# Reordering the start, the maxima and the mixed-head attention of a six-stage perceiver kernel

## The edit

In stage A the row scales and the validity arithmetic move from VectorE to GpSimd, where a power of -1 takes the place of the reciprocal. The last unit is selected by VectorE alone, out of the exponentials of all scores. The context is loaded in blocks of 112 and 12 partitions. The transforms of the convolution kernel move behind the gather of batch 1, cut into parts, with one copy out for both halves; both sets of film bias rows come ahead of the gather, the values of the context are made for both batch rows at once, and two key steps change places. The load of the feed-forward weights moves behind the stacking of the first keys. In stage E the first 16 maxima are taken two banks at a time and the second half's queries come after them. In stage F the queries aren't padded, the products run per head, the values come first, and GpSimd scales six of the eight blocks. Products with no use run in two norms or waits.

```diff
@@ stage A, TensorE: order behind key step 12
             gather(0)
+            pe_key(pe, mm, 13)
             gathered_turn(0)
+            pe_key(pe, mm, 14)
+            pe_key_low(pe, mm, 14)
             turn_powers(2)
             turn_powers(3)
-            mean(2)
             lag_products(0)
             lag_products(1)
-            pe_key(pe, mm, 13)
-            context_values(0)
-            kernel_dft(pe, mm, 0)
+            mean(2)
             film_rows(pe, mm, 0)
-            pe_key_low(pe, mm, 13)
-            kernel_dft(pe, mm, 1)
             mean(3)
+            film_rows(pe, mm, 1)
             gather(1)
+            kernel_dft(pe, mm, 0, 0, 2)
             gathered_turn(1)
-            context_values(1)
+            kernel_dft(pe, mm, 0, 2, 4)
+            context_values()
+            kernel_dft(pe, mm, 0, 4, 6)
@@ stage B, TensorE
             film(0)
-            film_rows(pe, mm, 1)
-            pe.wait_ge(S["kfreq"], 2)
+            kernel_dft(pe, mm, 0, 6, LB)
+            kernel_dft(pe, mm, 1, 0, LB)
...
-            pe_key(pe, mm, 14)
             pe_key(pe, mm, 15)
+            pe_fill(pe, mm, 1)
             pe_key(pe, mm, 16)
@@ stage A, VectorE: the last selection
+            def chosen_last(js):
+                q = (UNITS - 1) % 2
+                v.scalar_tensor_tensor(rest[q][:, js], rest[q][:, js], LOW, scores[q][:, js], ALU.is_equal, ALU.mult
+                                       ).then_inc(S["probs_last"], 1)
...
-            row_scale(r)
-            dve.wait_ge(S["exps"], r + 1)
-            v.tensor_tensor(rest[r % 2][:, 0:LAST_CUT], scores[r % 2][:, 0:LAST_CUT], rest[r % 2][:, 0:LAST_CUT], ALU.subtract
-                            ).then_inc(S["probs_last"], 1)
+            dve.wait_ge(S["topk"], UNITS)
+            dve.wait_ge(S["exps"], UNITS)
+            chosen_last(slice(0, LAST_CUT))
+            row_scale(UNITS - 1)
+            chosen_last(slice(LAST_CUT, J))
@@ stage A, GpSimd
+            def row_scale(r):
+                q, b, hp = r % 2, r // 2, r % 2
+                pool.wait_ge(S["zsum"], r + 1)
+                own.step(g.tensor_tensor(rowst[:, q, 2:3], rowst[:, q, 1:2], minus_one, ALU.pow))
+                g.tensor_scalar(rowdiag[b][hp], twice_eye, rowst[:, q, 2:3], qmask[:, b:b + 1], ALU.mult, ALU.mult
+                                ).then_inc(S["rowdiag"], 1)
             def prob(r):
+                row_scale(r)
                 pool.wait_ge(S["exps"], r + 1)
                 g.tensor_tensor(rest[r % 2], scores[r % 2], rest[r % 2], ALU.subtract).then_inc(S["probs"], 1)
@@ loads
-                load(ctxN[0:EC, 0:NJ - 1, :], ins["ctx"][b, 0:(NJ - 1) * EC, :].rearrange("(c p) d -> p c d", p=EC), "ctxN_in")
-                load(ctxN[0:keys_of(NJ - 1), NJ - 1, :], ins["ctx"][b, (NJ - 1) * EC:J, :], "ctxN_in")
+                whole, rest_ = ins["ctx"][b, 0:(NJ - 1) * EC, :].rearrange("(c p) d -> p c d", p=EC), ins["ctx"][b, (NJ - 1) * EC:J, :]
+                for ps in (slice(0, EVEN), slice(EVEN, EC)):
+                    load(ctxN[ps, 0:NJ - 1, :], whole[ps], "ctxN_in")
+                for ps in (slice(0, EVEN), slice(EVEN, keys_of(NJ - 1))):
+                    load(ctxN[ps, NJ - 1, :], rest_[ps], "ctxN_in")
...
-            sp.wait_ge(S["kfreq"], 2)
-            load(wB2_all, ins["wB2"], "wB2_in")
             sp.wait_ge(S["cx_psum"], 2)
             stack(0)
+            sp.wait_ge(S["kfreq"], 1)
+            load(wB2_all, ins["wB2"], "wB2_in")
@@ stage E
+            def max_pair(s, n):
+                g, w = s * NM + n, MAXED[0][1]
+                dve.wait_ge(S["E_s_psum"], g + 2)
+                v.tensor_reduce(emx[s % 2][:, n // len(PIECES), n % len(PIECES):n % len(PIECES) + 2],
+                                PS[:, piece_bank(s, n):piece_bank(s, n) + 2, 0:w], AXX, ALU.max, negate=True
+                                ).then_inc(S["E_max"], 2)
...
                 scores_piece(0, n)
-                if n == 3:
-                    queries(1)
+            queries(1)
             maxima_rows(0)
+            pe.wait_ge(S["values"], IN_QUERIES + 1)
+            idle_products(mm, 6, 2)
@@ stage F, TensorE
-                    i_ = mm(PS[0:KEYS, 2 * w + c // 4, (c % 4) * P:(c % 4 + 1) * P], fk[:, c, w, :],
-                            fqz[:, c, w].rearrange("p i h -> p (i h)"), start=True, stop=True)
+                    for h in range(2):
+                        hs = slice(h * AD, (h + 1) * AD)
+                        i_ = mm(PS[0:KEYS, 2 * w + h, c * T:(c + 1) * T], fk[hs, c, w, :], fq[hs, c, w, :],
+                                start=True, stop=True)
...
             for h in range(2):
-                pe.wait_ge(S["F_exp"], h + 1)
-                i_ = mm2(PS[:, 4 + h, :], xs, [wF["tv"][:, k, h * 512:(h + 1) * 512] for k in range(2)])
+                i_ = mm2(PS[:, h, :], xs, [wF["tv"][:, k, h * 512:(h + 1) * 512] for k in range(2)])
...
             for w in range(B):
+                pe.wait_ge(S["F_early"], w + 1)
+                pe.wait_ge(S["F_late"], B)
+                turned_mix(w, range(LATE))
+            for w in range(B):
                 pe.wait_ge(S["F_p"], w + 1)
+                turned_mix(w, range(LATE, 8))
@@ stage F, GpSimd
+                pool.wait_ge(S["F_exp"], w + 1)
+                own.step(g.tensor_tensor(fst[w][:, 24:24 + LATE], fst[w][:, 16:16 + LATE], small[:, 64:64 + LATE], ALU.pow))
+                g.tensor_tensor(fd[w][:, 0:LATE, :], fd[w][:, 0:LATE, :],
+                                fst[w][:, 24:24 + LATE].unsqueeze(2).to_broadcast([P, LATE, KEYS]), ALU.mult
+                                ).then_inc(S["F_early"], 1)
@@ stage G, TensorE
             mm(o, ones[0:1, :], row_of["b2_1"], start=True, stop=False)
+            idle_products(mm, 2, 6)
```

More of the change, by code:

```diff
@@ L297, in perceiver @@
         fk = z.take(8, 2, KEYS)
-        fqz = z.take(8, 2, T, 2)
+        fq = z.take(8, 2, T)
         z = Arena(Z, z_free)
@@ L379, in rstd, with idle_products @@
             g.tensor_tensor(bn[:, 9:10], bn[:, 8:9], mhalf[:], ALU.pow).then_inc(S["ln_rstd"], 1)
+        def idle_products(mm, bk, n):
+            for _ in range(n):
+                mm(PS[:, bk, 0:P], ones[:], ones[:], start=True, stop=True)
         def pe_turn(pe, bk, x):
@@ L471, in perceiver, with kernel_dft, kfreq_out @@
         UNITS = 2 * B
[L473 to L485, removed]
+        def kernel_dft(pe, mm, n, first_, last_):
+            if first_ == 0:
+                pe.wait_ge(S["lagprod"], n + 1)
+                pe.wait_ge(S["kdft_in"], 16)
+                pe.wait_ge(S["meanT"], 4)
+            o = PS[:, 5, n * P:(n + 1) * P]
+            for a in range(first_, last_):
+                mm(o, kdft[:, a, :], lagprod[:, 8 * n:8 * n + 8, a, :], start=a == 0, stop=False, skip_group_check=True)
+            if last_ == LB:
+                mm(o, kdft[0:1, 0, :], row_of["D_skip"][:, n * P:(n + 1) * P], start=False, stop=True, skip_group_check=True
+                   ).then_inc(S["kfreq_psum"], 1)
+        def kfreq_out(act):
+            act.wait_ge(S["kfreq_psum"], 2)
+            cp(kfreq[:], PS[:, 5, 0:D]).then_inc(S["kfreq"], 1)
         SCORE_BANK = (0, 4, 0, 0)
@@ L703, in exps_all @@
                 act.wait_ge(S["top8"], r + 1)
-                nc.scalar.activation(scores[r % 2], scores[r % 2], ACT.Exp, bias=rowst[:, r % 2, 0:1])
+                i_ = nc.scalar.activation(scores[r % 2], scores[r % 2], ACT.Exp, bias=rowst[:, r % 2, 0:1])
+                if r == UNITS - 1:
+                    i_.then_inc(S["exps"], 1)
             def exps_rest(r):
@@ L710, in exps_rest @@
                                      accum_out=rowst[:, q, 1:2]).then_inc(S["zsum"], 1)
-                for js in (slice(0, J),) if r < UNITS - 1 else (slice(0, LAST_CUT), slice(LAST_CUT, J)):
-                    nc.scalar.activation(rest[q][:, js], rest[q][:, js], ACT.Exp, bias=rowst[:, q, 0:1]
-                                         ).then_inc(S["exps"], 1)
+                if r < UNITS - 1:
+                    nc.scalar.activation(rest[q], rest[q], ACT.Exp, bias=rowst[:, q, 0:1]).then_inc(S["exps"], 1)
             def mean_out(b):
@@ L746, in act_A @@
             copy(1)
+            act.wait_ge(S["valid"], 2)
+            cp(valid, PS[:, 5, 448:448 + B]).then_inc(S["valid"], 1)
+            for n in range(3):
+                act_key(act, n)
             exps_rest(0)
-            for n in range(7):
+            for n in range(3, 7):
                 act_key(act, n)
@@ L766, in act_A @@
             gather_out(0)
+            act_key(act, 13)
             cx_out(0)
             exps_all(3)
+            act_key(act, 14)
+            act_key_low(act, 14)
             powers_turned(2)
@@ L864, in topk @@
                     src = rest[q]
-                    if i == 0 and r >= 1:
-                        row_scale(r - 1)
                 last.then_inc(S["topk"], 1)
[L869 to L882, removed]
-                topk(r)
-            r = UNITS - 1
```

(80 more changed lines are left out.)

116 lines of the change are left out of this document (55 added, 61 removed).

## What the kernel has to compute

```python
x = x + _L0_xattn_ref(_layernorm(x), ctx_768, ...)   # stages A and B of the kernel
x = x + _L0_attn_ref(_layernorm(x), ...)             # C
x = x + _L0_ffn_ref(_layernorm(x), ...)              # D
x = x + _L1_xattn_ref(_layernorm(x), ctx_768, ...)   # E: softmax over 1601 keys, 16 heads
x = x + _L1_attn_ref(_layernorm(x), ...)             # F
x = x + _L1_ffn_ref(_layernorm(x), ...)              # G
# A and B
scores = einsum('bthd,bghd->bhtg', Q, K) / sqrt(DH)                    # 4 heads
topv, topi = top_k(scores, 32); attn = scatter(softmax(topv), topi)
c_t = einsum('btg,bgd->btd', attn.mean(axis=1), x_vision @ Wv)
x = layernorm(x_text); scale, shift = split(c_t @ W_film_in + b_film_in)
y = s4d(x * (1 + mod_gate * scale) + mod_gate * shift)                 # irfft(rfft(x) * rfft(K)) + x * D_skip
xt = x_text + film_out(y); xt = xt + ffn(layernorm(xt)); return layernorm(xt)
# F
k, v = concat(mem_k, k), concat(mem_v, v)                              # 16 + 64 keys
dots = einsum('bhij,hk->bkij', einsum('bhid,bhjd->bhij', q, k) * SCALE, pre_proj)
dots = keep_top_64(causal(dots)); attn = softmax(dots)
attn = einsum('bhij,hk->bkij', attn, post_proj)
return einsum('bhij,bhjd->bhid', attn, v) @ Wo + bo
```

## Where the time went without the edit

| | us |
|---|---|
| median of 3 runs | 319.17 (315.80 to 322.76) |
| profiled execution, its own time | 322.85 |
| its span, slowest core (core 3) | 321.0 |
| spans of the other cores | 301.7 to 318.6 |
| TensorE busy on core 3 | 282.9 (88%) |
| VectorE, ScalarE, GpSimd busy | 176.1, 127.0, 77.7 |
| mean granted TensorE clock, core 3 (cores 0 to 7) | 0.846 (0.846 to 0.939) |
| chain that ended last | TensorE 62%, VectorE 16%, DMA 8%, issue 6%, ScalarE 5% |

### Its profile

One profiled execution on the slowest core, in us unless ns is written; L12 is line 12 of the kernel. 1 busy time (PEld: TensorE's weight loads), 2 busy tenths in 40 slices (PEclk: granted clock), 3 DMA queues, 4 the chain that ended last, 5 costly groups with the idle time before them and its releaser, 6 DMA issues.

```text
span 321.0 us, 6555 instructions; the slowest of 8 cores (301.7 to 321.0 us)
## 1 busy us (share of the span) xinstructions
PE 282.9 (88%) x2779; PEld 203.8 (63%) x2779; DVE 176.1 (55%) x368; ACT 127.0 (40%) x245; POOL 77.7 (24%) x125
## 2 busy tenths in 40 slices
PE   7899499887968998999999999599999979968793
PEld 7454255557856466877789875366666839727582
DVE  4999999999810131136245338876777130492103
ACT  4254457684521023433421033245555803266030
POOL 2869993995610001020000120200000000000000
PEclk9999699999986568888888888668889999979768
DMA  6962181002269944976030097200000024000000
GB/s 156 248 194 73 43 299 47 1 0 57 66 231 293 202 75 91 196 253 290 2 99 2 0 349 263 35 2 5 2 5 2 6 63 200 0 2 0 0 2 17
DMA packets 11769, 31.07 MB, mean 97 GB/s; under 512 B 3637, under 2 KB 7737, under 8 KB 10715
## 3 DMA queue, kind: packets, MB, share of 16 engines
q1 hardware_dynamic: 11444, 30.37, 32.6%
q10 hardware_dynamic: 296, 0.28, 0.3%
HBM read 25.38 MB, written 0.13 MB: 79 GB/s over the span
## 4 chain that ended last, share of the span: by engine, by line
PE 62%; DVE 16%; DMA 8%; issue 6%; ACT 5%; POOL 1%; POOLq 0%; SPq 0%; DVEq 0%
DMA z_region<-in_ctx 7%; PE PS L1421 5%; PE PS L1950 5%; PE PS L1471 5%; PE PS L1951 4%; PE PS L459 4%; PE PS L1449 4%; PE PS L460 4%; PE PS L412 3%; PE PS L413 3%; DVE z_region L858 2%; ACT z_region L347 2%; PE PS L1025 2%; PE PS L579 2%; DVE z_region L855 2%
## 5 line engine op out<-in xcount | busy, mean ns | idle before, releaser
L379 POOL TENSOR_TENSOR bn<-bn,mhalf 128x1 f32<-128x1 f32 x10 | 6.2, 620 | 181.8 <-DVE bn L361 181.8
L347 ACT ACTIVATE z_region<-PS 128x256 f32<-128x256 f32 (+11 forms) x42 | 24.2, 620 | 52.7 <-PE PS L383 19.7
L1623 DVE TENSOR_REDUCE keys_region<-PS 128x1 f32<-128x401 f32 (+1 forms) x64 | 34.1, 571 | 11.2 <-PE PS L1421 10.8
L1579 ACT ACTIVATE keys_region<-PS 124x1024 f32<-124x1024 f32 (+1 forms) x28 | 26.7, 962 | 21.7 <-PE PS L1449 21.4
L347 ACT ACTIVATE keys_region<-PS 128x400 bf16<-128x400 f32 (+8 forms) x48 | 21.5, 482 | 25.9 <-PE PS L413 14.2
L858 DVE MATCH_REPLACE8 z_region<-z_region 128x1601 f32<-128x1601 f32 x16 | 29.0, 1811 | 0.0
L855 DVE MAX8 z_region<-z_region 128x8 f32<-128x1601 f32 x15 | 27.4, 1825 | 0.3
L347 ACT ACTIVATE values_region<-PS 124x256 f32<-124x256 f32 (+2 forms) x28 | 12.0, 429 | 37.6 <-PE PS L460 33.2
L1421 PE MATMUL PS<-z_region,keys_region 97*64 97x400 bf16 (+1 forms) x128 | 24.2, 410 | 0.8 <-DVE keys_region L1623 0.7
L1449 PE MATMUL PS<-keys_region,z_region 100*64 100x128 bf16 (+2 forms) x416 | 22.0, 243 | 1.3 <-ACT keys_region L347 1.2
L1449 PEld LDWEIGHTS PS<-keys_region,z_region 100*64 100x64 bf16 (+2 forms) x416 | 17.6, 123 | 5.9 <-ACT keys_region L347 2.0
(11 more groups left out here) (326 smaller groups left out, 535.7 us busy)
## 6 DMA issues: line engine op xcount, KB each, us to landing
z_region<-keys_region SPq DMA_DIRECT2D x24, 200.1 KB, 5.3
w_region<-in_wD SPq DMA_DIRECT2D x1, 4008.0 KB, 14.2
w_region<-in_wF SPq DMA_DIRECT2D x1, 3072.0 KB, 11.6
z_region<-in_ctx SPq DMA_DIRECT2D x2, 1116.0 KB
w_region<-in_wB SPq DMA_DIRECT2D x1, 2048.0 KB, 16.0
values_region<-in_wG SPq DMA_DIRECT2D x1, 2048.0 KB, 7.6
w_region<-in_wB SPq DMA_DIRECT2D x1, 1792.0 KB
z_region<-in_wC SPq DMA_DIRECT2D x1, 1412.0 KB, 13.4
```

Of the source, the lines that this page charges most:

```text
L347: return nc.scalar.activation(o, i, ACT.Copy, scale=scale)
L1579: nc.scalar.activation(eP[g % RING][0:r, 0:n, :], PS[0:r, 2 * (g % 2):2 * (g % 2) + n, :], ACT.Exp).then_inc(S["E_p"], 1)
L1623: v.tensor_reduce(emx[s % 2][:, n // len(PIECES), n % len(PIECES):n % len(PIECES) + 1], PS[:, piece_bank(s, n), 0:js[1] - js[0]], AXX, ALU ...
```

## On the chip

The edit saved 8.4% of the run time.

| | before | changed |
|---|---|---|
| median on the first chip, us | 321.77 (315.80 to 326.39, 10 runs) | 306.53 (296.56 to 316.86, 9 runs) |
| ratio of comparable runs, 95% interval | | 0.9156 (0.9026 to 0.9286) |
| profiled execution, its own time, us | 322.85 | 316.86 |
| its span, slowest core, us | 321.0 (core 3) | 315.1 (core 6) |
| spans of the other cores, us | 301.7 to 318.6 | 296.4 to 314.9 |

The change is faster by 8.4% (7.1 to 9.7%), where 319.17 to 306.0, 4.1%, was forecast. The ratio leaves out executions in which cores were held at a lower clock, six of the nine of the changed kernel. The other three took 296.56 to 297.86 us, and the kernel before had no run under 315.80 us on this chip; lowest against lowest the two give 0.939. On a second chip the ratio is 0.9495 (0.9326 to 0.9664).

The account below looks back on a forecast made before the run. TensorE was taken to bound the kernel almost throughout (88% busy), though waiting or at a lower clock where the change acts. Gains of about 5, 1, 4 and 2 us: 319 less 12 or 13 gives 306 us, range 299 to 313.

Parts of the forecast that it names:

- The first two stages: Stages up to the gather of batch 1: transforms moved, context load respread, exponential pass dropped; net gain about 5 us.
- The transforms and the wait for the context: Ahead of batch 1's gather: 6.8 us of transforms and averaging plus a 2.61 us context wait, at most 9.4 us off.
- GpSimd's extra work: First two stages: GpSimd takes over row scales and validity arithmetic, giving back perhaps 2 to 3 us by later powers.
- The strongest way to the other side: GpSimd delays the powers and feed-forward weights arrive late: 5 us lost, other gains gone, 321 us; slower had chance 0.04.
- The last cross-attention: Queries no longer part the maxima and pairs save fixed cost on eight reductions; later queries take some back: 1 us gain.
- Mixed heads: Mixed-head attention: early values and GpSimd scaling start four copies some 3 us sooner, half-depth products save a little: 4 us.
- the last stage: Last stage, at granted clock 0.74: idle products during the norm should win back some 2 us.

## Afterwards

### Why the gain was larger than forecast

The forecast was 306.0 us from 319.17, a gain of 4.1%. The measured median was 306.53 us, and that it falls on the forecast is chance: the kernel before stood at 321.77 us beside it, and comparable runs, of 296.56 to 297.86 us, give 8.4% (ratio 0.9156, 0.9026 to 0.9286). On a second chip the same two kernels gave 0.9495 (0.9326 to 0.9664), 310 to 294 us, about 16 us or 5%. Of these the traces account, stage by stage, for 14.4 us on one core, against a forecast sum of 12 to 13. The rest of the first ratio goes together with the clock of the kernel before on the first chip: four of its cores were granted 0.81 of the clock or less from about 84 to 245 us in the profiled execution, and they spanned 310.6 to 321.0 us where the two cores that were never at 0.81 spanned 301.7 and 305.0. The changed kernel had cores at 0.81 in its profiled execution there, too. What made the two kernels differ by more on that chip than on the second wasn't tried, and stays open.

**Main cause.** The time came out of two waits of TensorE at the start of the kernel: for the copies of the key pieces, which stood on ScalarE behind exponentials that had to wait for the top 32 of the first unit, and for the context, which was loaded in blocks of 124 partitions. Both had stretches at half clock behind them. With the exponentials alone put back ahead of the first key pieces on ScalarE (a move that the diff above leaves out), the kernel took 302.99 us (0.9808 of the kernel before on the same chip); with the context alone loaded in blocks of 124 partitions again, 303.76 us (0.9864); with the mixed heads alone as before, 299.88 us (0.9705). The whole change took 294.28 us on another chip (0.9495). Core 6 on both sides (before on the first chip, changed on the second), at full clock or half but never at 0.81, us:

| stretch | before | changed | that part undone, over the cores |
|---|---|---|---|
| first key matmul to gather of batch 0 | 41.0 | 35.0 | 39.0 to 44.4 (exponentials first) |
| gather of batch 0 to end of gather of batch 1 | 28.5 | 21.9 | 28.4 to 31.2 (blocks of 124) |
| from there to the norm's turn in stage B | 20.1 | 17.7 | |
| feed-forward of stage B | 15.2 | 19.5 | 14.4 (weights loaded early) |
| stages C and D | 39.9 | 39.7 | |
| stage E | 74.4 | 75.6 | 73.2 to 75.3 (maxima, queries as before) |
| stage F | 38.5 | 35.1 | 38.5 to 40.2, cores not at 0.81 (mixed heads and the norm ahead as before) |
| stage G | 15.2 | 13.6 | 13.6 to 15.3, cores not at 0.81 (no idle products) |
| span | 301.7 | 287.3 | |

Point by point:

- The first two stages were to gain about 5 us net. This is the step that failed: the term was mis-sized. The four rows of the table from the first key matmul to the feed-forward give 6.0 + 6.6 + 2.4 - 4.3 = 10.7 us on this core. What was left out was the key pieces, 6.0 us: ScalarE waited 6.58 us for the top 32 of the first unit with the copies of the key pieces behind that wait, so TensorE idled 4.58 us and then ran pairs of key matmuls in 1.54 us instead of 0.84. The forecast read this stretch only from the last average on, and took no account of what the changed order on ScalarE released.
- The transforms and the wait for the context were to bring at most 9.4 us. This was nearly reached (6.6 + 2.4 = 9.0), though the bound was taken from idle time and moved work and the gain came in part another way: the load was three times as fast (204 GB/s against 67), so there was no wait, and no half clock after the gather, where the kernel before had it on this core from 101 to 111 us. The transforms themselves stayed on TensorE's path, as forecast. With the slow load put back, their move bought nothing: TensorE waited 6.48 us for the context.
- GpSimd's extra work was expected to cost 2 to 3 us through later powers. No such wait shows: the longest of TensorE in the stretch ahead of the gather, 1.33 us, is for a copy of ScalarE's.
- The strongest way to the other side, late weights for the feed-forward of stage B, did happen: a wait of 3.34 us and half clock behind it, 19.4 to 20.5 us instead of 14.4. It cost some 5 us, but out of a larger gain. With these weights loaded ahead of the stacked keys the kernel took 291.58 us (0.9434).
- The last cross-attention was to gain 1 us and lost 1 to 5 instead (75.6 to 78.1 us against 73.4 to 74.5 on cores not at 0.81 before). Taking the maxima in pairs gained little at full clock: up to the transposed maxima 15.3 us instead of 15.5, with waits of VectorE of 0.42 and 0.52 us where one of 0.71 had been. On three cores TensorE fell to half clock there; the waits were 1.82 and 1.80 us and the stretch took 18.3. The second half's queries came 2.1 us late on every core, and from the transposed maxima to the first product with the values it took 9.1 to 9.6 us instead of 7.6. With maxima and queries as before, the stage took 73.2 to 75.3.
- Mixed heads, 4 us, and the last stage, 2 us, held in the main: 3.4 and 1.6 on this core. Undone, the first costs 3.4 to 5.1 us, the norm ahead of it included, and the second 1.6 on two of four cores and nothing on the other two.
- So the errors partly cancel: 5.7 us more than forecast in the first two stages, about 2 us less in the last cross-attention and 1 less behind it, 14.4 us on this core. Of the slowest core more can come off, since before the change the first key stretch took 38.3 to 44.4 us, one core with another, and 34.1 to 35.4 after it.

On the clock: behind the waits of 4.58 us for the key pieces, 6.48 for the slow load and 3.34 for the late weights the rows show a granted clock of 0.50 (a window of 6.3 us in the kernel before, behind the 4.58 us wait, is 0.50 throughout), the lower of TensorE's two levels, 1.2 and 2.4 GHz. The Trainium skill, "TensorE: Matmul & The Clock Gate", Part 1, says that the clock falls to the lower level when the engine idles and comes back with work; the trace agrees, with 1.54 us after the wait for what took 0.84 before it. In the paired maxima three cores fell to that level behind waits of at most 0.82 us.

### What to carry to other kernels

Price a wait of a TensorE-bound kernel with the half clock behind it: 3.34 us of late weights cost 5 here. When a diff reorders a helper engine's list, look up what each moved entry waited for in the trace of before and who stood behind it; here three copies moved ahead of two exponentials were worth at least as much as the whole mixed-head rework (302.99 us with the first undone, 299.88 with the second). And look at the partition count of every large load: the DMA share of a window shows at once whether it holds about a quarter of the engines (0.28) or nearly all (0.85).

### What was not expected of the hardware

- A load of the same bytes ran at 64 to 67 GB/s in blocks of 124 partitions and at 204 GB/s in blocks of 112 and 12.
- In the paired maxima TensorE fell to half clock on three of eight cores (mean 0.72), with waits of only 0.16, 0.82 and 0.36 us in the rows ahead of the fall, while five cores with the same program stayed at 1.00; on one of these the same waits were 0.17, 0.82 and 0.36 us. A reduction of two banks took 0.93 to 0.99 us where two of one bank took 1.06.
- Without the six products with no use in the last norm, TensorE ran at half clock behind that norm on two of four cores that weren't held at 0.81, and the stage took 15.2 or 15.3 us; on the other two it took 13.6, as on all eight cores with the products.
